# Attention and normalisation in one block, with a part of the roots on GpSimd

**Trace summary.** The page is one execution under the profiler, slowest core; times in us unless marked ns, Lnnn a source line. Parts: engine busy times, 40 slices in busy tenths (PEclk is TensorE's granted clock), DMA queues, the critical chain, the costliest instruction groups (busy, mean ns, idle before and its releaser), DMA issues. The chain is left out here.

```text
span 553.5 us, 12282 instructions
## 1 busy us (share of the span) xinstructions
PE 501.4 (91%) x4595; PEld 348.2 (63%) x4595; DVE 427.3 (77%) x984; ACT 356.8 (64%) x681; POOL 192.1 (35%) x248
## 2 busy tenths in 40 slices
PE   8999879799999999999997989999999566998797
PEld 3676335377888888788886677777777453333242
DVE  4889978688857575766654798898998487699887
ACT  0635525366465665646463668898988891999594
POOL 3000000469930000100000657877766274556400
PEclk9999999899999999999999999999999987999989
DMA  6940000022222232323220000000000000000024
GB/s 212 362 165 1 1 1 1 0 78 79 89 84 90 83 88 75 97 71 98 87 62 0 2 3 2 3 4 5 2 4 3 1 1 0 2 0 0 1 104 200
DMA packets 16554, 29.93 MB, mean 54 GB/s; under 512 B 4696, under 2 KB 4984, under 8 KB 16240
## 3 DMA queue, kind: packets, MB, share of 16 engines
q1 hardware_dynamic: 13312, 25.56, 14.2%
q10 hardware_dynamic: 3056, 3.56, 1.9%
q0 software_dynamic: 128, 0.03, 0.0%
HBM read 24.84 MB, written 4.31 MB: 53 GB/s over the span
## 5 line engine op out<-in xcount | busy, mean ns | idle before, releaser
L830 ACT ACTIVATE moe_high<-moe_act_h 128x512 fp32r<-128x512 f32 x64 | 40.4, 631 | 63.1 <-DVE moe_act_h L911 62.0
L1368 POOL TENSOR_TENSOR att_probs<-att_probs,att_inv 128x512 f32<-128x512 f32 x63 | 66.8, 1089 | 37.1 <-DVE att_inv L1284 37.0
L894 DVE TENSOR_TENSOR moe_low<-moe_act_h,moe_high 128x512 fp32r<-128x512 f32 x64 | 46.5, 726 | 25.6 <-ACT moe_high L830 24.4
L996 POOL COPY mask_pad<-gate_high 128x32 f32<-128x32 f32 x16 | 5.0, 341 | 171.5 <-POOLq L504 97.6
L911 DVE TENSOR_TENSOR moe_act_h<-moe_act_h,big 128x512 f32<-128x512 f32 x56 | 40.5, 723 | 17.8 <-ACT moe_act_h L841 17.8
L742 PE MATMUL main_bank<-moe_high,w_high 128*128 128x512 f32 x128 | 51.5, 402 | 1.7 <-DVE moe_low L894 1.7
L841 ACT ACTIVATE moe_act_h<-main_bank,b 128x512 f32<-128x512 f32 x64 | 43.6, 681 | 13.5 <-PE main_bank L713 13.2
L742 PE MATMUL main_bank<-moe_low,w_high 128*128 128x512 f32 x128 | 50.7, 396 | 0.0
L742 PE MATMUL main_bank<-moe_high,w_low 128*128 128x512 f32 x128 | 50.4, 394 | 0.0
L1273 DVE TENSOR_REDUCE att_neg_max<-main_bank 128x8 bf16<-128x512 f32 x64 | 40.9, 683 | 11.0 <-PE main_bank L1145 11.0
L1734 PE MATMUL ffi_bank<-ffi_xq,ints_t 128*128 128x512 bf16 (+1 forms) x192 | 46.0, 386 | 3.6 <-DVE big L1759 3.3
(11 more groups left out here) (279 smaller groups left out, 1300.8 us busy)
## 6 DMA issues: line engine op xcount, KB each, us to landing
big<-gate_dram SPq DMA_DIRECT2D x56, 256.0 KB, 3.1
x_all<-in_x SPq DMA_DIRECT2D x8, 512.0 KB, 9.8
out<-ffo_y SPq DMA_DIRECT2D x8, 512.0 KB, 2.6
big<-in_w ACTq DMA_DIRECT2D x1, 1024.0 KB, 7.9
big<-in_w SPq DMA_DIRECT2D x1, 1024.0 KB, 19.6
big<-in_down ACTq DMA_DIRECT2D x1, 704.0 KB, 15.8
big<-in_gate ACTq DMA_DIRECT2D x1, 640.0 KB, 10.0
big<-in_up ACTq DMA_DIRECT2D x1, 640.0 KB, 12.3
```

The source lines that it names most:

```text
L830: nc.scalar.activation(high[:, n % 2, :], act_h[:, n % 2, :], ACT.Copy).then_inc(high_ready, 1)
L894: nc.vector.tensor_tensor(low[:, n % 2, :], act_h[:, n % 2, :], high[:, n % 2, :].bitcast(F32), ALU.subtract).then_inc(low_ready, 1)
L1368: nc.gpsimd.tensor_tensor(part, part, bcast_last(inv[:, g, :], SEQ), ALU.mult).then_inc(norm_ready, 1)
```

**Starting point.**

| | us |
|---|---|
| median of 3 runs (lowest, highest) | 556.3 (555.04, 562.97) |
| the profiled execution's own time | 555.57 |
| its span in the profile | 553.5 |
| busy: TensorE, VectorE, ScalarE, GpSimd | 501.4, 427.3, 356.8, 192.1 |
| attention, first to last instruction (from the timeline) | 304.5 to 441.8 |
| normalisation, to the last of the scales (from the timeline) | 442.1 to 467.1 |
| mean granted TensorE clock, share of full | 0.984 |

**Computes.**

```
x = x + experts(cond(x))
q, k, v = (x @ Wq.T, x @ Wk.T, x @ Wv.T)         # 16 heads of 16
attn = softmax(where(mask, -inf, q @ k.T * scale))
out = (attn @ v) @ Wo.T
xn = out / sqrt(mean(out * out) + 1e-6) * rms_scale
xn = xn * (1 + sc) + shift
scale = sigmoid(clip) * max(abs(xn)) / 127       # over all tokens
x = x + ffn(fake_quant(xn, scale))
```

**Modification.** Attention and normalisation become one block; the normalisation's steps are put by hand between those of the last two quads, with their own order on each engine. The roots of token tiles 0 to 15 are computed by GpSimd with a power of -0.5 and one step of refinement, in four parts after the quads 11 to 14; those of tiles 16 to 23 and 24 to 31 still go through ScalarE's root. Chunk 1 is scaled by VectorE and chunk 3 by GpSimd, the others by ScalarE. The last quad's fourth product, which VectorE did, goes to GpSimd. The squares of the last four quads move to the end. In quad 2 the first half of a projection stands after the shifts. The table for the exponentials is loaded ahead of the experts' last key copy, and six filler products follow the experts' last products on TensorE. The scratch of the normalisation lies over the projection weights, which are free by then.

```diff
                 occupy(nc, w, out_bank[0], 3)
                 chunks(pe, body)
+                occupy(nc, w, h1_bank[0], 6)
 
...
                         ahead(c, n, more, high_before)
+                        if n == NE - 1 and not more:
+                            nc.scalar.activation(w["loaded"][:, :], w["clips"][:, 0:1], ACT.Exp)
                         if n in BANK_STEPS and BANK_STEPS.index(n) not in V_BANKS and not first:
...
                 chunks(act, body)
-                nc.scalar.activation(w["loaded"][:, :], w["clips"][:, 0:1], ACT.Exp)
...
+        tokens = big[:, 0:KT * TOK].rearrange("p (t n) -> p t n", t=PAIRS)
+        xn = big[:, 2 * KT * TOK:3 * KT * TOK].rearrange("p (c k n) -> p c k n", c=CHUNKS, k=KT)
...
+        SCALED_V, SCALED_G = 1, 3
+        SCALED_A = (0, 2, 4, 5, 6, 7)
+
+        def free_scaled(engine, c):
+
+            if c < 2:
+                engine.wait_ge(qkv_done, 6)
+            else:
+                engine.wait_ge(norm_turned, (c - 1) * KT)
+
...
-                    if live(u - 2):
+                    if live(u - 2) and u > 2:
                         project(u - 2, 0)
...
+                    if u == 2:
+                        project(0, 0)
...
+                def norm_turn(c):
+
+                    if c == SCALED_V:
+                        pe.wait_ge(scaled_v, 1)
+                    elif c == SCALED_G:
+                        pe.wait_ge(scaled_g, 1)
+                    else:
+                        pe.wait_ge(scaled_a, SCALED_A.index(c) + 1)
+                    if c == 0:
+                        pe.wait_ge(exp_ready, GROUPS * QUADS)
+                    for f in range(KT):
+                        need(pe, gained_ready, (c - 2) * KT + f + 1)
+                        for t in range(TILES):
+                            last = nc.tensor.transpose(norm_bank[2 * (c % 2) + f][:, block(t)], scaled[c % 2][:, t, block(f)],
+                                                       w["ident"][:, :])
+                        last.then_inc(norm_turned, 1)
+
                 occupy(nc, w, bank[7], 4)
                 every_quad(step)
+                turn(last_quad, 0)
+                turn(last_quad, 1)
+                norm_turn(0)
+                turn(last_quad, 2)
+                turn(last_quad, 3)
+                norm_turn(1)
+                for p in range(2):
+                    project(last_quad - 1, p)
+                values(last_quad)
+                norm_turn(2)
+                for p in range(2):
+                    project(last_quad, p)
+                for c in range(3, CHUNKS):
+                    norm_turn(c)
+                pe.wait_ge(turned_copied, GROUPS * QUADS)
+                occupy(nc, w, all_bank, 12)
...
-                def last_normalise():
-
-                    v.wait_ge(inv_ready, GROUPS * QUADS)
-                    part = probs[:, GROUPS - 1, :].rearrange("p (h n) -> p h n", n=SEQ)
-                    nc.vector.tensor_tensor(part, part, bcast_last(inv[:, GROUPS - 1, :], SEQ), ALU.mult).then_inc(last_norm, 1)
...
-                    if u == QUADS + 1:
-                        rms_scales(nc, w, v, me, 0, squared, rms_ready, root_ready)
...
+                        if u == last_quad:
+                            rms_mean(nc, w, v, 0, squared, rms_ready)
...
+                def scale(c):
+
+                    v.wait_ge(early_rms, 1)
+                    free_scaled(v, c)
+                    for t in range(TILES):
+                        at = c * TILES + t
+                        last = nc.vector.tensor_scalar(scaled[c % 2][:, t, :], tokens[:, at, :], w["rms_inv"][:, at:at + 1], None,
+                                                       ALU.mult)
+                    last.then_inc(scaled_v, 1)
...
+                heads_rest(last_quad - 1)
+                scale(SCALED_V)
+                gain(0)
+                gain(1)
+                largest(0)
+                rms_inverse(nc, w, v, me, 0, root_ready, inv_rms)
+                gain(2)
+                largest(1)
+                heads_rest(last_quad)
+                gain(3)
+                largest(2)
+                gain(4)
+                rms_mean(nc, w, v, 1, squared, rms_ready)
+                largest(3)
+                rms_inverse(nc, w, v, me, 1, root_ready, inv_rms)
+                for c in range(5, CHUNKS):
+                    gain(c)
+                    largest(c - 1)
+                largest(CHUNKS - 1)
...
+                def scale(c):
+
+                    free_scaled(pool, c)
+                    for t in range(TILES):
+                        at = c * TILES + t
+                        last = nc.gpsimd.tensor_scalar(scaled[c % 2][:, t, :], tokens[:, at, :], w["rms_inv"][:, at:at + 1], 1.0,
+                                                       ALU.mult, ALU.mult)
+                    last.then_inc(scaled_g, 1)
+
+                mine = Order(pool, rms_g)
+
+                def early_roots(part):
+
+                    at = slice(0, RMS_EARLY)
+                    ms, root, inv = w["ms"][:, at], w["root"][:, at], w["rms_inv"][:, at]
+                    if part == 0:
+                        pool.wait_ge(squared, RMS_EARLY)
+                        mine.link(nc.gpsimd.tensor_scalar(ms, w["sq_sum"][:, at], 1.0 / D, EPS_RMS, ALU.mult, ALU.add))
+                    else:
+                        mine.wait()
+                    if part < 2:
+                        half = slice(part * RMS_EARLY // 2, (part + 1) * RMS_EARLY // 2)
+                        mine.add(nc.gpsimd.tensor_tensor(inv[:, half], ms[:, half], w["power"][:, half], ALU.pow))
+                    elif part == 2:
+                        mine.link(nc.gpsimd.tensor_tensor(root, inv, inv, ALU.mult))
+                        mine.link(nc.gpsimd.tensor_tensor(root, root, ms, ALU.mult))
+                        mine.add(nc.gpsimd.tensor_scalar(root, root, -0.5, 1.5, ALU.mult, ALU.add))
+                    else:
+                        mine.link(nc.gpsimd.tensor_tensor(inv, inv, root, ALU.mult))
+                        mine.link(nc.gpsimd.tensor_scalar(inv, inv, w["no_key"][:, 0:1], None, ALU.add))
+                        nc.gpsimd.sem_inc(early_rms, 1)
+
                 keys(0)
                 nc.gpsimd.memset(v_bd[:, :, :, :, :, :, :], 0.0).then_inc(v_cleared, 1)
-                every_quad(step)
+                mine.add(nc.gpsimd.memset(w["power"][:, :], -0.5))
+                nc.gpsimd.memset(ones[:, :], 1.0).then_inc(ones_set, 1)
+                for u in range(QUADS):
+                    step(u)
+                    if u >= QUADS - 5 and u < last_quad:
+                        early_roots(u - QUADS + 5)
+                normalise(last_quad, 2)
+                normalise(last_quad, 3)
+                shift(0)
+                shift(1)
+                scale(SCALED_G)
+                for c in range(2, CHUNKS):
+                    shift(c)
...
-                    if u == QUADS + 1:
-                        rms_roots(nc, w, act, 0, rms_ready, root_ready)
-                    if live(u - 3):
+                    if live(u - 3) and u < last_quad:
                         square(u - 3)
                     if live(u):
                         values(u)
-                    if u == QUADS:
-                        nc.scalar.activation(w["loaded"][:, :], w["clips"][:, 0:1], ACT.Sqrt)
+
+                def scale(c):
+
+                    if c * TILES < RMS_EARLY:
+                        act.wait_ge(early_rms, 1)
+                    else:
+                        act.wait_ge(inv_rms, 1 if c * TILES < RMS_SPLIT else 2)
+                    free_scaled(act, c)
+                    for t in range(TILES):
+                        at = c * TILES + t
+                        last = nc.scalar.activation(scaled[c % 2][:, t, :], tokens[:, at, :], ACT.Copy, scale=w["rms_inv"][:, at:at + 1])
+                    last.then_inc(scaled_a, 1)
 
                 nc.scalar.activation(k_eo[:, 0, :, :, :, 0, :].rearrange("p t k b n -> p (t k b) n"), k_all[:, 0, :, :], ACT.Copy,
                                      scale=par[:, 0:1]).then_inc(half_ready, 1)
@@ -1477,150 +1644,65 @@
                     last_high(f)
                 act.wait_ge(v_cleared, 1)
                 every_quad(step)
-
-
+                heads(last_quad - 1)
+                scale(0)
+                turned_copy(last_quad, 0)
+                turned_copy(last_quad, 1)
+                keep(last_quad - 2)
+                turned_copy(last_quad, 2)
+                turned_copy(last_quad, 3)
+                rms_roots(nc, w, act, 0, rms_ready, root_ready)
+                scale(2)
+                keep(last_quad - 1)
+                heads(last_quad)
+                square(last_quad - 3)
+                square(last_quad - 2)
+                scale(4)
+                keep(last_quad)
+                square(last_quad - 1)
+                square(last_quad)
+                rms_roots(nc, w, act, 1, rms_ready, root_ready)
```

(103 more changed lines are left out.)

12 lines of the change are left out of this document (added).

**After the run.** The edit saved 0.64% of the run time.

The changed kernel takes 554.76 us (median of 20, 552.68 to 558.27) against 558.26 us (median of 20, 555.04 to 564.46) of the kernel before in the same comparison: ratio 0.9936, interval 0.9912 to 0.9961. It is faster, by less than 2%.

The account below looks back on a forecast made before the run. Attention's steps pass through TensorE, VectorE's reductions, ScalarE and GpSimd's products; VectorE limits normalisation. 556.3 - 0.8 (front) - 2.7 (tail) + 1.0 (GpSimd) = 553.8, leaned to 553.3 us for the profiled 555.6; range 549.5 to 557.0.

Parts of the forecast that it names:

- The front: Between experts and attention: table load hidden in ScalarE's gap, six fillers keep TensorE until about 303.4; 0.8 us won, not 1.5.
- The tail: End of attention: first chunks normalised in VectorE's gaps, last reduction at 462 to 463 instead of 465.1; about 2.7 us won.
- the last quad's chain: Joined tail: values, heads, projection, keep, squares, roots still gate chunks 6 and 7; squares' end near 448, not 442.
- The forecast's own sum: Tail: from squares near 448, mean, root, inverse and three chunks at 2.46 us to the last reduction at 462 to 463.
- The cost on GpSimd: Attention's last quads: new roots stand right before the third product; four parts at 0.25 us beyond the slack, 1.0 us lost.
- The way to a slower kernel: GpSimd in attention: half of the power takes about 4 us, stretching two steps by 3.5 us each; time 560 us.

**Why the prediction was right, and where its steps were not.**

The forecast was 553.3 us, 0.5% less than before, within 549.5 to 557.0; 554.76 us and a gain of 0.64% were measured. The total held, but one of its steps was too large, its own sum did not reach the end that it named, and one cause was missing. Of the 3.5 us between the medians 1.4 us come from that missing cause, so that the gain came out near the forecast is in part luck.

**The main cause of the outcome.** The medians differ by 3.5 us, in two shares. The larger, 2.1 us, is the planned one, an earlier start of attention and a shorter tail; the smaller, 1.4 us, is the end of a group of long executions that the kernel before had. With the table load and the fillers alone the ratio was 0.9977 instead of 0.9936, so the joined block gives the rest of the ratio. Of 60 executions of the kernel before, 22 took 560 to 565 us; without these its median in the comparison is 556.85 us instead of 558.26, so they are 1.4 us of the gain. They come in the main from TensorE's clock: TensorE stood idle 2.45 us between the experts and attention, and in both long executions that were traced the granted clock then was 0.50 (1.2 instead of 2.4 GHz) for the first 10 us of attention, which cost 4.7 us. A second fall, some 20 us behind the end of the first and after a wait of 1.83 us, cost 1.5 us more, and attention as a whole took 5.6 us longer. The other 20 long executions were not traced. The change fills that idle time with six filler products and moves a 1.28 us table load out of it. In 62 executions of six kernels with these fillers the spread from lowest to highest was 3.3 to 5.6 us per kernel, against 9.4 to 11.4 us before. The fillers alone were enough: with only these added to the kernel before, and a wait of 1.14 us left, none of 12 executions was above 557.75 us. With the wait lengthened to 3.56 us instead, 9 of 12 took 560 us or more, and the median was 561.64 against 557.8 us. The table load moved without the fillers was not run; it would leave a wait of about 1.0 us, an estimate (2.45 less 1.28 and 0.20 us), and may be enough too.

Of the other 2.1 us the first two traces account for 1.4: 0.83 us less between experts and attention and 1.39 us less in the joined tail, 0.77 us more in attention. The last 0.7 us are within the scatter of traces: the first trace of before has the shortest of seven tails with the old code (36.90 to 38.25 us, 37.45 in the middle), and beside that middle value the changed tail, 35.51 us, is 1.9 us shorter. The two traces differ by only 0.8 us in their spans, since the feed-forward part took 1.0 us more after the change, at a granted clock of 0.61 in the first 8 us behind the last scale, where the trace of before had 0.79.

**The front: 0.8 us won by the moved table load, the fillers taking the rest of 1.5 us.** The step was right in size: 2.39 us became 1.56. It missed what the fillers do: they were counted as a cost of 0.7 us and nothing else. A row showed TensorE's wait of 2.45 us at this place, and the three times of before, 555.04, 556.3 and 562.97 us, gave reason to suspect that something differs from one execution to the next.

**The tail: 2.7 us won, with the last reduction ending at 462 to 463.** It ended at 463.3, with attention's earlier start already in it, and from the last reciprocal of attention to the last scale the tail got 1.4 us shorter (1.9 us beside the middle of seven traces). I had named the last quad's chain as what gates the last chunks, and that was right: with its split of heads put ahead of one gain and one reduction on VectorE, the tail fell by another 2.8 us and the kernel took 549.77 us. The term was mis-sized because only ScalarE's queue was searched for what stands ahead of the chain, not VectorE's: the split started at 442.28, 3.3 us after its input was copied, and the squares ended at 448.7 where 448.0 was forecast, although attention began 1.2 us earlier. And TensorE's work behind its wait was taken at the full clock: the last projection took 2.93 us instead of 1.69. With 16 fillers in each of the tail's two gaps the clock was 1.00 there, the projection took 1.69 us, the tail was 2.6 us shorter and the kernel took 550.81 us.

The forecast's own sum falls short of the end that it names. From 448.0, mean, root and inverse (1.8 us in the kernel before), 1.45 us to the first gain and three chunks at 2.46 us lead to 458.6, so some 4 us of the 462 to 463 had no term. The trace shows what filled them. The inverse ended at 453.60, 4.9 us after the last square, because VectorE took the mean only at 450.63, behind a reduction and a gain; from the next gain at 454.30 to the end four reductions and three gains took 9.0 us. That the end was met within 0.3 us is therefore luck.

**The cost on GpSimd: 0.25 us for each of four parts, 1.0 us.** The total was close and its split was not: the two powers cost 0.4 and 0.8 us, the third part at most 0.3 us (8.19 us in its step against 7.92 without it), the fourth nothing (5.56 us in its step with it and without it). With the same parts placed where GpSimd idles, the steps of both powers fell back to 7.3 us and the kernel took 552.14 us. The way to a slower kernel, 4 us for a half of the power, did not come: it takes 1.7 to 1.8 us.

On the clock, the Trainium skill (TensorE: Matmul & The Clock Gate, Part 1: The HAM clock gate) says that a gate passes half or all of the clock's pulses according to how busy the engine has recently been, and that the cost varies from run to run of the same kernel. The traces agree: the clock was 1.00 or 0.50 behind the same 2.45 us wait, and 22 of 60 executions were long. The same part puts the cost of the ramp below 1% of a typical span. The fall at the start of attention took 4.7 us of 554 here, 0.8%, which agrees; with the second fall attention took 5.6 us more, 1.0%, where the whole change won 0.6%.

On the table load, the Trainium skill (ScalarE: Activation LUTs, What ACT_TABLE_LOAD costs) gives 1283 ns and a drain of about 1380 ns for every switch to a different set. The load took 1.28 us in the kernel before, but the next activation started 0.01 us behind its end (302.70 to 303.99), so no drain was paid in this place.

**What to carry to other kernels.**

Where engines meet at a block's end, look at TensorE's wait and at the single execution times: a wait of 2.45 us cost 4.7 us there in some executions and nothing in others, and six fillers, 1.47 us of TensorE's time, are cheap beside it. When stages are interleaved by hand, go through every engine's queue and ask what stands ahead of the chain that ends last; work that is merely ready belongs behind it. Small work on a helper engine cost nothing where that engine waits anyway, and 0.4 to 0.8 us of its 1.7 to 1.8 us when it stood ahead of products that others wait for.

**What was not expected of the hardware.**

- The same code with the same 2.45 us wait of TensorE was met by the full clock in some executions and by half of it in others. In the two traces of the latter kind half the clock lasted some 10 us, although TensorE had work all that time.
- In these two the clock fell once more, to 0.59 and 0.58 between 336 and 340 us, behind a wait of only 1.83 us; the two traces of short executions have the same wait there and a clock of 1.00.
- A wait of 3.56 us, longer than that, was followed by a shorter stretch of half the clock (0.50 and 0.80 in the two stretches from 308 to 316) and by less loss, 2.5 us. So the loss did not grow with the wait in these three traces.
- Twelve activations of 64 x 1 values took 1.21 us together, 0.1 us each, where a single one shows 0.20 us.
- A power on GpSimd takes 1.64 to 1.83 us for 128 x 8 values, where a product of 128 x 512 values takes 1.04 us.
